# A cross-feature tower on one core: first filter between the selections, dense rows late, three banks for the second group's sums

### Which function is being tuned?

```python
e = stack([tbl_f[ids[:, f]] for f in range(32)], axis=1)        # 512 x 32 x 32
prev, outs = e, []
for W in (filter_0, filter_1):                                  # (1, 32*32, 128), (1, 32*128, 128)
    z = einsum('bhd,bmd->bhmd', e, prev)
    z = z.reshape(b, h * m, d)
    prev = relu(einsum('bpd,pn->bnd', z, W[0]))
    outs.append(prev)
h = concatenate([concatenate(outs, axis=1).sum(-1), dense_ctx], axis=1)   # 512 x (256 + 16)
h = relu(h @ W_top1 + b_top1)                                   # 512
h = relu(h @ W_top2 + b_top2)                                   # 256
y = h @ W_top3
```

### What does the change do?

The first filter's steps on VectorE come between the fourth and the sixth selection; the units are selected in another order. The dense rows and their weights are split and turned in the last group but one. The second group's turn is made before the first group begins, in a bank of its own, and its sums use three banks, at earlier steps. Of the second filter's eight pieces ScalarE casts five and GpSimd three; GpSimd splits the last four, VectorE the first four. The second half of that filter is loaded once the gathers of tile 0 have landed. Eight gathers of tile 1, not twelve, come ahead of the groups. The warming matmuls are fewer and some are wider. In the top network the late tile's first layer begins before the early tiles' second layer ends, and ScalarE's order follows.

```diff
-FIRST_TURN_AT, FIRST_SUMS_AT, FIRST_L1_AT = 1, {2: 0, 4: 1, 6: 2, 9: 3}, {6: 0, 8: 1, 10: 2, 13: 3}
+FIRST_SUMS_AT, FIRST_L1_AT = {1: 0, 2: 1, 4: 2, 6: 3}, {5: 0, 6: 1, 8: 2, 10: 3}
+FIRST_X_HIGH_AT, FIRST_T_HIGH_AT = 3, 7
-FIRST_GATHERS = 12
+FIRST_GATHERS = 8
-WARM_START, WARM_MIDDLE, WARM_ROWS = 20, 18, 6
+WARM_START, WARM_MIDDLE, WARM_ROWS, WARM_HIGH = 10, 9, 4, 2
-ACT_UNITS, UNIT_ORDER = (4, 5), (0, 1, 2, 4, 3, 5)
+ACT_UNITS, UNIT_ORDER = (4, 5), (0, 4, 1, 5, 2, 3)
-SPLIT_AT, HIGHS_EARLY, ACT_PIECES, WT1_D_AT = {0: 4, 1: 5}, 2, 6, 7
-HELPED = (2, 4, 6)
+HIGHS_EARLY, ACT_PIECES = 2, 5
+HELPED = (1, 3, 5, 7)
+W0_AFTER, DENSE_GROUP, DENSE_AT, WT1_D_AT, WT1_D_LO_AT = 4, GROUPS - 2, 0, 4, 7
 def sums_bank(n, kq):
-            return ps_act[kq - 1] if n == 0 and kq else ps_u
+            if n == 0:
+                return ps_act[kq - 1] if kq else ps_u
+            return ps_dve[kq - 1 + kq // 2] if n == 1 and kq in (1, 2) else ps_u
+        def turn_bank(n):
+            return ps_dve[1] if n == 1 else ps_u
 # sync: ahead of the second half of w1
+            sp.wait_ge(most_gathered, 16 * WARM_AFTER)
+            sp.wait_ge(gathered[0], 16 * (len(FETCHED) - WARM_AFTER))
 # gpsimd, behind its first gathers
+            pool.wait_ge(w1_in_late, 16)
             for i in range(ACT_PIECES, PIECES):
-                pool.wait_ge(w1_hi_late, i - ACT_PIECES + 1)
+                nc.gpsimd.tensor_copy(w1_hi[:, cols], w1_flat[:, cols]).then_inc(w1_hi_late, 1)
+            for i in (*range(ACT_PIECES, PIECES), *range(HALF_PIECES, ACT_PIECES)):
...
                 nc.gpsimd.tensor_tensor(out=w1_lo[:, cols], in0=w1_flat[:, cols], in1=w1_hi[:, cols].bitcast(f32),
                                         op=ALU.subtract).then_inc(w1_lo_late, 1)
 # tensor, pair_sums
-                elif n >= 1:
+                elif n >= 2:
                     pe.wait_ge(low_squared, KQ * n + kq)
+                elif n == 1 and kq == KQ - 1:
+                    pe.wait_ge(low_squared, KQ + 1)
 # tensor, dve_bank
+                if chunk == 0 and i == 0:
+                    pe.wait_ge(w1_lo_late, HALF_PIECES)
 # tensor, group
-                    if g == 0 and s == FIRST_TURN_AT:
-                        turn(1)
+                    if g == DENSE_GROUP and s == TURN_AT:
+                        turn_dense()
 # tensor, start
             for _ in range(WARM_START):
-                nc.tensor.matmul(banks[2][:, 0:P], ident_r[:, :], ident_r[:, :], start=True, stop=True)
+                nc.tensor.matmul(banks[2][:, :], ident_r[:, :], ident_r[:, :].unsqueeze(1).to_broadcast([P, BANK // P, P]),
+                                 start=True, stop=True)
...
-            pe.wait_ge(dense_staged, 1)
-            for t in range(TILES):
-                last = nc.tensor.transpose(banks[1][0:DENSE_ROWS, t * P:(t + 1) * P].bitcast(f32r), dense_n[:, t, :], ident_r[:, :])
...
             tail_layer1(0)
-            keep_warm(2)
+            turn(1)
 # tensor, end
             mlp_second(EARLY, banks[0:4], 0)
             turn_features(LATE, banks[3])
+            for m in range(HID1 // P):
+                late_first(m)
             mlp_second(EARLY, banks[0:4], 1)
             for m in range(HID1 // P):
-                mlp_first(LATE, banks[4:8], m)
+                late_first_end(m)
             mlp_third(EARLY, banks[2])
 # scalar, ahead of the groups
+            for i in range(HIGHS_EARLY):
+                w1_high(i)
             x_high_part(0)
             tail_high_part(0)
-            w1_high(0)
             evacuate(0)
-            w1_high(1)
+            x_high_part(1)
+            tail_high_part(1)
             for kq in range(SQUARED_BY_DVE):
                 square(0, kq)
-            x_high_part(1)
-            tail_high_part(1)
-            for i in range(HIGHS_EARLY, ACT_PIECES):
+            evacuate(1)
+            for i in range(HIGHS_EARLY, HALF_PIECES):
                 w1_high(i)
             high_part(0)
+            for i in range(HALF_PIECES, ACT_PIECES):
+                w1_high(i)
 # scalar, end
+            mlp_hidden1(EARLY, banks[0:4])
+            mlp_hidden2(EARLY, banks[0:4], 0)
+            copy_features(LATE, banks[3])
+            mlp_hidden2(EARLY, banks[0:4], 1)
+            mlp_hidden1(LATE, banks[4:8])
+            mlp_out(EARLY, banks[2])
 # vector
-            for n, u in enumerate(UNIT_ORDER):
+            for n in range(W0_AFTER):
+                pick_rows(n)
             dve.wait_ge(w0_in, 16 * W0_DMAS)
...
+            pick_rows(W0_AFTER)
             dve.wait_ge(w0t_high, 1)
...
             dve.wait_ge(diag_summed, 1)
...
+            for n in range(W0_AFTER + 1, len(UNITS)):
+                pick_rows(n)
...
+            w0_low()
+            w1_low(0)
             make_tail(0)
             x_low_part(0)
             tail_low_part(0)
             make_tail(1)
-            w0_low()
-            for i in range(HIGHS_EARLY):
-                w1_low(i)
+            w1_low(1)
+            x_low_part(1)
+            tail_low_part(1)
```

More of the change, by code:

```diff
@@ L100, in gathers_at @@
     spread = [(1, f) for f in range(FIRST_GATHERS, FIELDS)]
-    early = D_GROUP * 5
+    early = D_GROUP * 6
     step = D_GROUP * g + c
@@ L373, in _ @@
                 gather(1, f)
+            pool.wait_ge(w1_in_late, 16)
             for i in range(ACT_PIECES, PIECES):
                 cols = slice(i * BANK, (i + 1) * BANK)
-                pool.wait_ge(w1_hi_late, i - ACT_PIECES + 1)
+                nc.gpsimd.tensor_copy(w1_hi[:, cols], w1_flat[:, cols]).then_inc(w1_hi_late, 1)
+            for i in (*range(ACT_PIECES, PIECES), *range(HALF_PIECES, ACT_PIECES)):
+                cols = slice(i * BANK, (i + 1) * BANK)
+                if i < ACT_PIECES:
+                    pool.wait_ge(w1_hi_ready, i + 1)
+                else:
+                    pool.wait_ge(w1_hi_late, i - ACT_PIECES + 1)
                 nc.gpsimd.tensor_tensor(out=w1_lo[:, cols], in0=w1_flat[:, cols], in1=w1_hi[:, cols].bitcast(f32),
@@ L398, in turn @@
                     pe.wait_ge(staged, 2 * (n - 1))
-                if n >= 1:
+                if n >= 2:
                     pe.wait_ge(low_squared, KQ * n)
                 for c in range(D_GROUP):
-                    last = nc.tensor.transpose(ps_u[0:ROWS, c * P:(c + 1) * P].bitcast(f32r), xn[:, n % 2, c, :], ident_r[:, :])
+                    last = nc.tensor.transpose(turn_bank(n)[0:ROWS, c * P:(c + 1) * P].bitcast(f32r), xn[:, n % 2, c, :], ident_r[:, :])
                 last.then_inc(turned, 1)
@@ L479, in group, with turn_dense @@
                         dve_bank(chunk - BEHIND, i)
+            def turn_dense():
+                pe.wait_ge(dense_staged, 1)
+                pe.wait_ge(low_squared, KQ * GROUPS)
+                for t in range(TILES):
+                    last = nc.tensor.transpose(ps_u[0:DENSE_ROWS, t * P:(t + 1) * P].bitcast(f32r), dense_n[:, t, :], ident_r[:, :])
+                last.then_inc(dense_turned, 1)
             def turn_features(tiles, bank):
@@ L490, in mlp_first @@
             def mlp_first(tiles, hidden, m):
-                part, cols = mlp_part(tiles), slice(tiles.start * P, tiles.stop * P)
+                cols = slice(tiles.start * P, tiles.stop * P)
                 n = cols.stop - cols.start
                 if m == 0:
[L494 to L500, removed]
+                    pe.wait_ge(mlp_copied, 1)
+                    pe.wait_ge(mlp_in, 16 * MLP_DMAS)
+                    pe.wait_ge(dense_ready, 1)
+                    pe.wait_ge(wt1_d_steps, 1)
+                if m == 2:
                     pe.wait_ge(products, made_by_act(STEPS * GROUPS))
@@ L505, in mlp_first, with late_first, late_first_end @@
                 nc.tensor.matmul(bank[:, 0:n], wt1[:, 1, maps], f2[:, cols], start=False, stop=True).then_inc(h1_full, 1)
+            def late_first(m):
+                maps, cols = slice(m * P, (m + 1) * P), slice(LATE.start * P, LATE.stop * P)
+                if m == 0:
+                    pe.wait_ge(stt_done, STT_CHUNK * CHUNKS)
+                nc.tensor.matmul(banks[4 + m][:, 0:P], wt1_d_r[:, maps], dense_t[:, cols], start=True, stop=False)
+                nc.tensor.matmul(banks[4 + m][:, 0:P], wt1[:, 0, maps], f1[:, cols], start=False, stop=False)
+            def late_first_end(m):
+                maps, cols = slice(m * P, (m + 1) * P), slice(LATE.start * P, LATE.stop * P)
+                if m == 0:
+                    pe.wait_ge(mlp_copied, 2)
+                nc.tensor.matmul(banks[4 + m][:, 0:P], wt1[:, 1, maps], f2[:, cols], start=False, stop=True).then_inc(h1_full, 1)
             def mlp_second(tiles, hidden, m):
@@ L559, in keep_warm @@
                                      start=True, stop=True)
-            pe.wait_ge(picked, 1)
-            keep_warm(WARM_MIDDLE)
             pe.wait_ge(pick_ready, 2)
@@ L567, in _ @@
             last.then_inc(diag_summed, 1)
-            pe.wait_ge(dense_staged, 1)
-            for t in range(TILES):
```

(81 more changed lines are left out.)

### What does the profiler show before the change?

How to read it: one execution, slowest core, us unless ns; L and a number is a source line. 1 busy time by engine, 2 the same in 40 slices (tenths; PEclk the granted TensorE clock), 3 DMA queues, 4 the chain that set the end, 5 groups by cost and what they waited for, 6 DMA issues and landing times.

```text
span 901.3 us, 14616 instructions
## 1 busy us (share of the span) xinstructions
PE 889.2 (99%) x3985; PEld 727.4 (81%) x3985; DVE 763.1 (85%) x2392; ACT 767.2 (85%) x2456; POOL 731.0 (81%) x607
## 2 busy tenths in 40 slices
PE   8899999999999999999999999999999999999998
PEld 8578888888888888888888888888888888888874
DVE  6878888888888888888988888888888888888992
ACT  2788998988898998889999888999898889898852
POOL 6689888888898888889888888977778777777760
PEclk9999999999999999999999999999999999999999
DMA  9200000000000000000000000000000000000000
GB/s 233 75 4 4 4 3 4 3 4 4 4 3 3 4 4 4 3 4 3 4 2 4 4 3 4 2 2 1 1 1 1 1 1 1 1 1 1 1 1 0
DMA packets 11229, 9.22 MB, mean 10 GB/s; under 512 B 4426, under 2 KB 9818, under 8 KB 11147
## 3 DMA queue, kind: packets, MB, share of 16 engines
q1 hardware_dynamic: 5579, 4.98, 2.2%
q0 software_dynamic: 3520, 1.81, 1.3%
q10 hardware_dynamic: 2048, 1.50, 0.7%
HBM read 8.28 MB, written 0.00 MB: 9 GB/s over the span
## 4 chain that ended last, share of the span: by engine, by line
PE 97%; ACT 1%; DVE 1%; issue 1%; POOL 0%; POOLq 0%
PE bank L430 26%; PE bank L438 26%; PE bank L431 26%; PE bank L410 3%; PE bank L421 3%; PE bank L422 3%; PE bank L424 3%; PE bank L549 1%; PE bank L402 1%; PE bank L513 1%; PE bank L416 1%; PE bank L504 1%; PE bank L527 1%; PE bank L536 0%; PE bank L505 0%
## 5 line engine op out<-in xcount | busy, mean ns | idle before, releaser
L716 ACT ACTIVATE sb_prod<-bank,sb_emb 128x128 f32<-128x128 f32 x2036 | 575.1, 377 | 82.3 <-PE bank L438 77.4
L971 DVE SCALAR_TENSOR_TENSOR sb_acc<-bank,sb_emb,sb_acc 128x128 f32<-128x128 f32 x1792 | 503.2, 342 | 53.2 <-PE bank L438 52.8
L430 PE MATMUL bank<-sb_w_hi,sb_c_hi 128*128 128x512 f32 x1024 | 403.2, 394 | 0.7 <-ACT sb_c_hi L697 0.7
L438 PE MATMUL bank<-sb_w_hi,sb_c_lo 128*128 128x512 f32 x1024 | 399.4, 390 | 0.0
L431 PE MATMUL bank<-sb_w_lo,sb_c_hi 128*128 128x512 f32 x1024 | 399.2, 390 | 0.0
L303 POOL TENSOR_TENSOR sb_gpair<-sb_prod 128x1024 f32<-128x1024 f32 x128 | 307.5, 2402 | 96.7 <-ACT sb_prod L716 96.4
L430 PEld LDWEIGHTS bank<-sb_w_hi,sb_c_hi 128*128 128x128 f32 x1024 | 192.5, 188 | 41.0 <-ACT sb_c_hi L697 1.0
L438 PEld LDWEIGHTS bank<-sb_w_hi,sb_c_lo 128*128 128x128 f32 x1024 | 192.2, 188 | 41.2
L431 PEld LDWEIGHTS bank<-sb_w_lo,sb_c_hi 128*128 128x128 f32 x1024 | 192.7, 188 | 40.2
L306 POOL TENSOR_TENSOR sb_gsum<-sb_gpair 128x512 f32<-128x512 f32 x128 | 175.7, 1372 | 10.0
L292 POOL DMA_INDIRECT sb_emb<-tbl,sb_ids x110 | 107.1, 973 | 22.0 <-issue 9.6
(11 more groups left out here) (126 smaller groups left out, 462.9 us busy)
## 6 DMA issues: line engine op xcount, KB each, us to landing
sb_emb<-tbl,sb_ids POOLq DMA_INDIRECT x110, 2.4
sb_prod<-tbl SPq DMA_DIRECT2D x9, 120.0 KB
sb_wt<-W_top SPq DMA_DIRECT2D x2, 512.0 KB
sb_prod<-tbl SPq DMA_DIRECT2D x3, 140.0 KB
sb_gpair<-tbl ACTq DMA_DIRECT2D x3, 140.0 KB
sb_gfold<-tbl ACTq DMA_DIRECT2D x2, 140.0 KB
sb_w0m<-w_a ACTq DMA_DIRECT2D x1, 256.0 KB
sb_w0m_b<-w_b ACTq DMA_DIRECT2D x1, 256.0 KB
```

Source lines behind the costliest of these rows:

```text
L430: nc.tensor.matmul(bank[:, :], hi, w1_hi[:, cols], start=True, stop=False)
L438: nc.tensor.matmul(bank[:, :], lo, w1_hi[:, cols], start=False, stop=True).then_inc(full, 1)
L716: last_product = nc.scalar.activation(prod[:, k % PROD_RING, cols], bank[:, cols], ACT.Copy, scale=emb[:, t, h, d0 + c:d0 + c + 1])
L971: nc.vector.scalar_tensor_tensor(out=so_far, in0=bank[:, j * MAPS:(j + 1) * MAPS], scalar=emb[:, t, h, d:d + 1], in1=before, op0=ALU.mult, ...
```

### How long did it take before?

| what | value |
|---|---|
| median of 3 runs | 902.78 us (902.05 to 902.9) |
| profiled execution: its time, its span | 903.07 us, 901.3 us |
| TensorE matmul busy | 889.2 us, 99% of the span |
| VectorE, ScalarE, GpSimd busy | 763.1, 767.2, 731.0 us |
| share of PE in the chain that ended last | 97% |

### What happened to the run time?

New time over old: 0.9977, so close to no change.

The changed kernel takes 900.79 us (median of 12 runs, 899.52 to 901.29) against 902.65 us before (12 runs, 902.05 to 903.25): ratio 0.9977, 95% interval 0.9968 to 0.9986. It is faster by 1.9 us, where 5.6 us were forecast. The profiled executions took 903.07 us before and 900.89 us after, with spans of 901.3 and 899.1 us.

The account below looks back on a forecast made before the run. The prediction took the whole kernel to be bound by TensorE, with the change acting in the first 50 us and the top network: 3.1 + 1.0 + 1.8 - 0.3 = 5.6 us gained, giving 897.2 us, 80% range 894.3 to 899.8 us.

Parts of the forecast that it names:

- the term for the first group: Group 0: TensorE's 1.36 us wait goes, VectorE's two splits may take 3.45 instead of 1.28 us; 1.0 us gained.
- strongest way to a time that is not faster: GpSimd's seven pieces come late for the ninth step or slow VectorE's first low chain; 5 us stall, about 902.5 us.
- the front: Start to first group's turn: shorter warming and the dense part leaving bring the turn to about 27.1 us, 3.1 us gained.
- The late dense rows: The dense turn, moved inside a full TensorE stretch, costs 0.3 us there.
- The top's new order: Top network at the end: turning both orders removes waits for output copy, late relus, and a relu and copy; 1.8 us gained.

### Why was the prediction wrong?

The main cause of the small gain is one instruction. GpSimd was given four splits of the second filter to do without a break, 4.93 us from 33.62 us on, and VectorE's subtraction, which the first group's low part waits for, took 5.75 us where it takes 0.69 us alone. With GpSimd's splits held back until VectorE's were done, and nothing else changed, the kernel took 895.89 us instead of 900.79. With four more splits put into GpSimd's row, eight without a gap, it took 905.77 us.

- The step that failed is the term for the first group: a gain of 1.0 us, with VectorE's two splits ahead of the first low part at 3.45 us at worst. The 1.0 us was not worked out from its parts. The price of 3.45 us came from the trace before, where GpSimd had only two splits and VectorE got through after each of them. Here the pair took 6.35 us, the length of GpSimd's unbroken row and more. From the first turn to the third the profile shows a loss of 3.59 us (+4.75 - 1.16) where 1.0 us of gain was forecast. The Trainium skill, "SBUF — State Buffer", section "Who interferes with whom", says that a VectorE instruction with two SBUF inputs contends with a GpSimd instruction that reads SBUF. The trace agrees: 5.75 us with two SBUF inputs, 0.69 us for the subtractions with one input in PSUM, which run beside GpSimd all through the kernel.
- The prediction's strongest way to a time that is not faster named this: GpSimd's pieces slow VectorE's first low chain, and a stall of 5 us returns everything. The stall was that size (6.35 - 1.28 = 5.07 us). It did not return everything, because the front and the end gained more than was reckoned.
- The front, up to the first turn, was forecast to gain 3.1 us and gained 3.88, in part by luck. The first filter's steps between the selections cost 1.9 us, as forecast, and an earlier start of 2.0 us paid for them, so the last selection ends at nearly the same time (24.38 before, 24.27 after). The reason given for the earlier start was mistaken: ten wide warming matmuls took 4.63 us, as long as twenty narrow ones (4.53 us), and not 2.3 us; the time came from faster matmuls behind them, the 18 spreading ones in 2.23 us instead of 4.10. Two later kernels, which changed only GpSimd's splits, have profiles with the same warming matmuls and the spreading at 4.10 us again, so the earlier start is not owed to the new warming alone. The gain that shows is behind the selections: the turn follows the last one by 2.06 us instead of 5.83.
- The late dense rows were priced at 0.3 us, that of their turn alone. Their stretch lost 1.34 us, because their two subtractions met GpSimd's sums: they took 1.16 and 2.17 us on VectorE. With these two on GpSimd the kernel took 899.77 us, 1.0 us less.
- Between the third group's turn and the last group's another 0.35 us was lost in the profile, which was not foreseen: one VectorE instruction that reads SBUF alone took 3.22 us at 83.54 us beside GpSimd, where it took 0.60 us at most before, and TensorE waited 0.54 us at 87.85 us for VectorE's work behind it. In the profiled execution with GpSimd's splits made twice the same instruction took 0.41 us, and TensorE did not wait there; no run changed this alone.
- The top's new order was forecast to gain 1.8 us and gained 3.58. The two waits that it was to remove, 0.8 us of TensorE for a relu and a copy and 1.0 us of a copy and late relus ahead of the late tile's second layer, are gone from the chain. The rest goes with the clock: before, the granted clock was 0.54 between 891.0 and 893.4 us, behind the first of these waits, and four matmuls of the third layer took 2.05 us where they take 1.38 us now, with the clock full from 884 us to the end. No run took the clock and the waits apart.

With the two collisions taken out the kernel takes 894.22 us, 8.4 us below before (902.65): the expected gains were there, and larger than forecast.

### What carries over to other kernels?

Before work is moved to GpSimd, look for VectorE instructions in the same stretch that read SBUF only. Price each, at worst, by the end of GpSimd's unbroken row (5.75 us here) and not by one GpSimd instruction (1.76 us in the kernel before). If one of them stands on the critical path, let GpSimd start its row behind it: one added wait was worth 4.9 us here. The same holds for work moved to VectorE into a stretch that GpSimd fills; a small instruction of 0.87 us became 2.17 us.

### What did the hardware show that was not expected?

- Two rows of GpSimd instructions without a gap kept VectorE's instruction out to their end: it took 5.75 us at four splits and 8.21 us at eight, and ended 0.55 and 0.56 us after the row. Elsewhere VectorE got in earlier. A gap of 0.36 us in GpSimd's row let one subtraction through, and the next one went through between two splits that followed each other at once (1.75 us, and 1.72 us for the split behind it). In the kernel before, VectorE also got in between two splits of GpSimd (1.76 and 1.77 us against GpSimd's 1.37 and 1.74). Why it did there and not in the rows of four and eight stays open.
- Early matmuls whose code is the same need not run at the same pace: the 18 spreading matmuls took 2.23 us in the changed kernel and 4.10 us in the one with eight splits in a row, where the first turn came at 28.66 instead of 26.33 us. In that kernel the 2.33 us did not show in the time, since VectorE's instruction ended with GpSimd's row anyway (six runs within 0.44 us).
